# Local mixing one step behind the turning, cross attention with scores two tiles ahead, and shifted norms one step later, announced tile by tile

## What was changed

Local attention keeps two tiles of turned probabilities, and its mixing and its projection out each go one step later, so that the loop has one step more. Cross attention keeps two tiles of probabilities (the second in the buffer of the local values), makes the scores of two tiles before the loop, and takes one step a tile: 7 steps where there were 10. The norm after the shift through DMA comes a step later, which with the loop's step makes a layer two steps longer. Every norm counts up its semaphore for each tile, and TensorE waits for each tile before it turns it; GpSimd, which takes a whole norm, waits for four. A sample's body has 81 steps where it had 80.

```diff
-BODY_STEPS = 8 + LAYERS * (1 + 2 * TILES + 1 + 2 + TILES + 1 + 5) + 7 + 2 * TILES + 2 + 7 + 4
+CROSS_STEPS = 2 + TILES + 1
...
+BODY_STEPS = 8 + LAYERS * (1 + 2 * TILES + 1 + 2 + TILES + 2 + 6) + 7 + CROSS_STEPS + 7 + 4
...
         prob = [w[:, 0:HEADS * CTX].rearrange("p (h k) -> p h k", h=HEADS) for w in work]
+        cprob = [[p, v[:].rearrange("p a n -> p (a n)")[:, 0:HEADS * CTX].rearrange("p (h k) -> p h k", h=HEADS)]
+                 for p, v in zip(prob, v_loc)]
         lprob = [w[:, 0:2 * HEADS * KEYS].rearrange("p (b h k) -> p b h k", b=2, h=HEADS) for w in work]
-        lpt = [w[:, 2 * HEADS * KEYS:3 * HEADS * KEYS].rearrange("p (h q) -> p h q", h=HEADS) for w in work]
+        lpt = [[w[:, 2 * HEADS * KEYS:3 * HEADS * KEYS].rearrange("p (h q) -> p h q", h=HEADS),
+                r[:].rearrange("p a t d -> p (a t d)").rearrange("p (h q) -> p h q", h=HEADS)] for w, r in zip(work, res_nrm)]
...
-                def transpose_tiles(name, src, u):
+                def transpose_tiles(name, src, u, ln=None):

                     bank = act_bank(name)
                     for t in range(TILES):
+                        if ln is not None:
+                            pe.wait_ge(ln_done[u], TILES * ln + t + 1)
                         last = nc.tensor.transpose(bank[:, t * P:(t + 1) * P], src[u][:, t, :], ident[:])
                     last.then_inc(act_filled, 1)

                 def transpose_norm(name, ln, u):
-                    pe.wait_ge(ln_done[u], ln + 1)
-                    transpose_tiles(name, nrm, u)
+                    transpose_tiles(name, nrm, u, ln)
...
                         scores(n, u)
                         yield
-                    for n in range(TILES):
-                        turn_probs(n, u)
+                    for n in range(TILES + 1):
+                        if n < TILES:
+                            turn_probs(n, u)
+                        if n >= 2:
+                            project_out(n - 2, u)
                         if n >= 1:
-                            project_out(n - 1, u)
+                            mix_values(n - 1, u)
                         if n + 2 < TILES:
                             scores(n + 2, u)
-                        mix_values(n, u)
                         yield
...
                         last.then_inc(dve_filled, 1)

-                    for n in range(TILES + 1):
-                        if n >= 1:
-                            ca_mix(n - 1, u)
-                        if n < TILES:
-                            ca_scores(n, u)
-                        yield
+                    for n in range(2):
+                        ca_scores(n, u)
+                        yield
+                    for n in range(TILES):
+                        ca_turn_probs(n, u)
                         if n >= 1:
                             ca_project_out(n - 1, u)
-                        if n < TILES:
-                            ca_turn_probs(n, u)
-                        yield
+                        if n + 2 < TILES:
+                            ca_scores(n + 2, u)
+                        ca_mix(n, u)
+                        yield
+                    ca_project_out(TILES - 1, u)
+                    yield

...
-                    transpose_tiles(("hT_first", u), res, u)
+                    transpose_tiles(("hT_first", u), res, u, LN_XATTN)
...
-                        transpose_tiles(("hTs", l, u), y, u)
+                        transpose_tiles(("hTs", l, u), y, u, LN_OUTER if l == 0 else None)
                         yield
                         yield from local_attention_steps(l, u)
+                        yield
...
                         exp_local(n, u)
                         yield
-                    for n in range(TILES):
-                        take_pt_hi(n, u)
+                    for n in range(TILES + 1):
+                        if n < TILES:
+                            take_pt_hi(n, u)
+                        if n >= 1:
+                            take_out(n - 1, u)
                         if n + 2 < TILES:
                             exp_local(n + 2, u)
-                        take_out(n, u)
                         yield
...
                         copy_bank(("oT_ca", t, u), hT[u][:, 0:2 * P], w=2 * P)

-                    for n in range(TILES + 1):
-                        if n >= 1:
-                            ca_take_out(n - 1, u)
-                        if n < TILES:
-                            ca_exp(n, u)
-                        yield
-                        if n < TILES:
-                            ca_take_ptb(n, u)
-                        yield
+                    for n in range(2):
+                        ca_exp(n, u)
+                        yield
+                    for n in range(TILES):
+                        ca_take_ptb(n, u)
+                        if n + 2 < TILES:
+                            ca_exp(n + 2, u)
+                        ca_take_out(n, u)
+                        yield
+                    yield

...
-                        last = nc.vector.tensor_scalar(dst[u][:, t, :], src[u][:, t, :], mv[u][:, t, 0:1], rstd[u][:, t:t + 1],
-                                                       ALU.subtract, ALU.mult)
-                    last.then_inc(ln_done[u], 1)
+                        nc.vector.tensor_scalar(dst[u][:, t, :], src[u][:, t, :], mv[u][:, t, 0:1], rstd[u][:, t:t + 1],
+                                                ALU.subtract, ALU.mult).then_inc(ln_done[u], 1)
...
-                def divide(u, number):
-                    invert_sums(u, number, 0)
+                def divide(u, t):
+                    number, b = sm_cross(t), t % 2
+                    invert_sums(u, number, b)
                     dve.wait_ge(rinv_ready[u], half_done(number, 1))
-                    some = prob[u][:, HALF:, :]
-                    nc.vector.tensor_tensor(some, some, rinv[u][:, 0, HALF:].unsqueeze(2).to_broadcast([P, HALF, CTX]),
+                    some = cprob[u][b][:, HALF:, :]
+                    nc.vector.tensor_tensor(some, some, rinv[u][:, b, HALF:].unsqueeze(2).to_broadcast([P, HALF, CTX]),
                                             ALU.mult).then_inc(probs_hi_ready[u], 1)
...
                     invert_sums(u, sm_local(l, 0), 0)
                     yield
-                    for n in range(TILES):
-                        take_pt_lo(n, u)
-                        if n >= 1:
-                            add_attention(n - 1, u)
+                    for n in range(TILES + 1):
+                        if n < TILES:
+                            take_pt_lo(n, u)
+                        if n >= 2:
+                            add_attention(n - 2, u)
                         if n + 1 < TILES:
                             invert_sums(u, sm_local(l, n + 1), (n + 1) % 2)
                         if n + 2 < TILES:
...
                         nc.vector.tensor_tensor(y[u][:, t, :], bank[:, 0:D], res[u][:, t, :], ALU.add).then_inc(dve_emptied, 1)

-                    for n in range(TILES + 1):
-                        if n < TILES:
-                            ca_take_scores(n, u)
-                            divide(u, sm_cross(n))
-                        yield
+                    ca_take_scores(0, u)
+                    yield
+                    ca_take_scores(1, u)
+                    divide(u, 0)
+                    yield
+                    for n in range(TILES):
+                        ca_take_pta(n, u)
                         if n >= 1:
                             ca_add(n - 1, u)
-                        if n < TILES:
-                            ca_take_pta(n, u)
-                            yield
+                        if n + 1 < TILES:
+                            divide(u, n + 1)
+                        if n + 2 < TILES:
+                            ca_take_scores(n + 2, u)
+                        yield
+                    ca_add(TILES - 1, u)

...
@@ -1476,7 +1495,7 @@
                       .then_inc(res_ready[u], 1)

                 def scale_norm(ln, u, gain, bias):
-                    pool.wait_ge(ln_done[u], ln + 1)
+                    pool.wait_ge(ln_done[u], TILES * (ln + 1))
                     link(nc.gpsimd.tensor_tensor(res[u][:], nrm[u][:], gain.unsqueeze(1).to_broadcast([P, TILES, D]), ALU.mult))
                     nc.gpsimd.tensor_tensor(res[u][:], res[u][:], bias.unsqueeze(1).to_broadcast([P, TILES, D]), ALU.add)\
                       .then_inc(res_ready[u], 1)
@@ -1489,9 +1508,9 @@
                     nc.gpsimd.tensor_tensor(some, some, by.unsqueeze(2).to_broadcast(list(some.shape)), ALU.mult).then_inc(ready[u], 1)

                 def cross_attention_steps(u):
-                    for t in range(TILES):
-                        divide_half(u, sm_cross(t), 0, prob[u], 0, probs_lo_ready)
-                        yield
+                    yield
+                    for t in range(TILES):
```

(39 more changed lines are left out.)

## What the kernel has to compute

```python
x = x + tanh(g_xattn[0]) * xattn0(layernorm(x), ctx)
x = x + tanh(g_ffn[0]) * local_layers(layernorm(x))
x = x + tanh(g_xattn[1]) * decoder(layernorm(x), ctx)
x = x + tanh(g_ffn[1]) * experts(layernorm(x))

def _layer(x, ...):                     # twice, 8 heads of 64, windows of 64
    q, k, v = split(shift_token(x) @ wqkv, 3)
    q, k = rotary_xpos(l2norm(q) * qs, l2norm(k) * ksc)
    x = x + local_attention(q, k, v) @ wo   # each window and the one before it
    h = layernorm(shift_token(x)) * lg + lb
    a, g = split(h @ w1 + b1, 2)
    return x + (a * gelu(g)) @ w2 + b2

def decoder(tgt, memory, ...):          # 8 heads of 16 in the cross attention
    ...
    a = softmax(einsum('bnhd,bmhd->bhnm', qh, kh) / sqrt(16))   # 512 x 154 a head
    x = _ln(x + einsum('bhnm,bmhd->bnhd', a, vh) @ mha_out_w.T + mha_out_b, ...)
    ...
```

## The kernel as it stood

| what | before |
|---|---|
| median of three runs | 977.48 us |
| the profiled execution's own time, its span | 978.57 us, 976.8 us |
| TensorE matmul busy | 733.9 us, 75% |
| VectorE busy | 561.6 us, 57% |
| ScalarE busy | 539.5 us, 55% |
| GpSimd busy | 300.9 us, 31% |
| granted TensorE clock, mean | 0.868 |
| shares of the chain that ended last | PE 40%, DVE 26%, ACT 22%, POOL 4%, issue 4% |

### One profiled run, no edit

The page is one execution under the profiler, slowest core; times in us unless marked ns, Lnnn a source line. Parts: engine busy times, 40 slices in busy tenths (PEclk is TensorE's granted clock), DMA queues, the critical chain, the costliest instruction groups (busy, mean ns, idle before and its releaser), DMA issues.

```text
span 976.8 us, 15754 instructions
## 1 busy us (share of the span) xinstructions
PE 733.9 (75%) x5368; PEld 479.6 (49%) x5368; DVE 561.6 (57%) x2212; ACT 539.5 (55%) x1347; POOL 300.9 (31%) x296
## 2 busy tenths in 40 slices
PE   5766487868576867577867867876887697878998
PEld 4344355546354655564444544544556455455443
DVE  4785455655565654746864755555665556474543
ACT  4436365565363545435678448577477477754433
POOL 3453313434233122322432523423523312231200
PEclk9877878988787978767999878999898899898999
DMA  8410010110100000021120120130020101102333
GB/s 268 142 39 1 12 39 1 24 27 8 42 1 11 2 1 1 2 74 36 38 71 23 33 60 22 28 82 1 11 60 23 44 22 28 33 12 91 99 103 96
DMA packets 37162, 41.83 MB, mean 43 GB/s; under 512 B 14345, under 2 KB 23771, under 8 KB 36955
## 3 DMA queue, kind: packets, MB, share of 16 engines
q1 hardware_dynamic: 37083, 40.83, 15.0%
HBM read 28.75 MB, written 2.62 MB: 32 GB/s over the span
## 4 chain that ended last, share of the span: by engine, by line
PE 40%; DVE 26%; ACT 22%; POOL 4%; issue 4%; SPq 1%; DMA 1%; DVEq 0%; POOLq 0%; ACTq 0%
ACT work L847 15%; PE act_psum L595 4%; PE moe_psum L605 4%; DVE work L1111 4%; DVE work L1134 3%; PE dve_psum L462 3%; PE dve_psum L431 3%; DVE res_nrm L1089 2%; DVE stats L1080 2%; PE act_psum L696 2%; PE dve_psum L699 2%; PE dve_psum L502 2%; PE act_psum L492 2%; PE act_psum L760 2%; ACT L959 1%
## 5 line engine op out<-in xcount | busy, mean ns | idle before, releaser
L1489 POOL TENSOR_TENSOR work<-work,rinv 128x512 f32<-128x512 f32 (+1 forms) x80 | 84.7, 1076 | 252.6 <-DVE rinv L1098 252.6
L847 ACT ACTIVATE work<-work,nbias,rnorm 128x128 f32<-128x128 f32 x256 | 122.7, 480 | 56.9 <-DVE nbias L1171 56.8
L431 PE MATMUL dve_psum<-wqkv,hTs 128*128 128x512 f32 x128 | 70.3, 676 | 17.7 <-ACT hTs L992 15.9
L1529 POOL TENSOR_TENSOR hT<-hT,work 128x512 f32<-128x512 f32 x32 | 40.6, 1270 | 123.1 <-DVE work L1134 123.0
L830 ACT COPY v_loc<-act_psum 77x512 f32<-77x512 f32 (+2 forms) x72 | 41.8, 582 | 57.2 <-PE act_psum L555 29.7
L1111 DVE CUSTOM_DVE_ANT_0 work<-dve_psum,masks 128x128 f32<-128x128 f32 x256 | 58.6, 284 | 18.4 <-PE dve_psum L462 18.2
L830 ACT COPY hT<-act_psum 128x512 f32<-128x512 f32 (+1 forms) x60 | 31.0, 520 | 68.6 <-PE act_psum L492 36.4
L1130 DVE TENSOR_TENSOR hT<-dve_psum,tab_a 128x512 f32<-128x512 f32 x32 | 22.0, 686 | 80.3 <-ACT res_nrm L858 38.3
L847 ACT ACTIVATE work<-work,nbias 128x154 f32<-128x154 f32 x128 | 52.3, 410 | 23.5 <-DVE nbias L1224 23.5
L492 PE MATMUL act_psum<-work,v_loc 128*64 128x64 f32 x1024 | 44.5, 251 | 25.7 <-DVE work L1177 18.1
L1471 POOL TENSOR_SCALAR rstd<-mv 128x4 f32<-128x4 f32 x36 | 10.1, 280 | 164.6 <-DVE mv L1083 164.6
(11 more groups left out here) (211 smaller groups left out, 1929.1 us busy)
## 6 DMA issues: line engine op xcount, KB each, us to landing
ahead<-cwT_dram SPq DMA_DIRECT2D x128, 64.0 KB, 2.0
v_loc<-v_loc SPq DMA_DIRECT2D x24, 256.0 KB, 3.7
kT<-cwT_dram SPq DMA_DIRECT2D x80, 64.0 KB, 2.0
qT<-cwT_dram SPq DMA_DIRECT2D x48, 64.0 KB, 2.0
wqkv<-in_wqkv_dram SPq DMA_DIRECT2D x2, 768.0 KB
res_nrm<-in_x_dram SPq DMA_DIRECT2D x4, 256.0 KB, 3.1
w_m<-in_w_m_dram SPq DMA_DIRECT2D x1, 1024.0 KB, 8.4
v_loc<-v_loc SPq DMA_DIRECT2D x8, 128.0 KB, 3.1
```

The lines of the kernel that those rows point to most:

```text
L431: nc.tensor.matmul(bank[:], h, attn_w[:, k * INNER:(k + 1) * INNER], start=True, stop=True)\
L847: last = nc.scalar.activation(weights[:, i, :], weights[:, i, :], ACT.Exp, bias=nbias[u][:, b, i:i + 1], scale=scale_of(i), accum_out=sums ...
L1489: nc.gpsimd.tensor_tensor(some, some, by.unsqueeze(2).to_broadcast(list(some.shape)), ALU.mult).then_inc(ready[u], 1)
L1529: nc.gpsimd.tensor_tensor(own, own, partners[u][:, t % 2, k, :], ALU.add).then_inc(turned_ready[u], 1)
```

## A guess before measuring

No engine was taken as full; dependencies that each in-order engine waits out set the end. Gains of 18, 21 and 8 us, 47 us in sum, were discounted to about 37 us, giving 940 us, range 916 to 968.

## Measured

Faster: a run takes 3.7% less time than it did.

The changed kernel takes 939.87 us, the median of four runs (937.33 to 944.34), against 975.7 us for the kernel before beside it: a ratio of 0.9629, with a 95% interval from 0.9587 to 0.967, or 36 us less. All times and ratios are of fast executions, within 1.5% of the fastest of their kernel; only one experiment, the cross attention alone in ten steps, had slower ones, three of ten (976.7 to 980.7 us). The profiled execution took 944.34 us.

A forecast was written before the change was run, and what follows sets the result against it.

The forecast's parts named there:

- local mixing: Local attention: TensorE's waits for the turned tile, 18.1 us, and mixed tile, 19.9 us, go; about half, some 18 us, saved.
- cross attention: Cross attention: exponentials leave the 12.6 us loop between mixings; 63 us over 16 tiles, a third counted, 21 us.
- norms: TensorE's 41.5 us of waits for norms: announcement by tile and later shifted norm give back perhaps a fifth, 8 us.
- cut by a fifth for waits that come up elsewhere: Discount on the whole sum of gains, for waits that come up elsewhere: 47 us becomes about 37 us.
- a layer's two added steps are order, not time: Local layers: moved work costs nothing by itself; instructions stay the same save a few more waits, and added steps cost nothing.
- The danger that the prediction named: Shifted slots' 3.93 us exponential passes meet, one more in each of eight layer runs: about 1,005 us; slower by over 0.5%, 0.09.

## Afterwards

### Why the time was right and the sum behind it was not

The prediction named 940 us, and the kernel takes 939.9. It got there by adding three parts, 18, 21 and 8 us for local mixing, cross attention and norms, cut by a fifth for waits that come up elsewhere. Only one of the three is what it was said to be: alone the parts bring 13, 3 and 2 us, about 18 in all, and the other 18 come only when they stand together, which the prediction did not have. That its sum met the time is luck.

**Local mixing: right.** The claim was that TensorE's waits for the turned and the mixed tile, 18.1 and 19.9 us, go, and that half of them is time: 18 us, some 14 after the cut. With the local mixing a step behind alone, the kernel took 964.5 us, a ratio of 0.9864, 13 us less. Both waits went (2.0 us are left of the second in the changed kernel), and part of them came up in the wait for GpSimd's scaled keys, which grew from 19.9 to 34.6 us.

**Cross attention: the mechanism right, its worth alone too high.** The claim was that the exponentials leave the loop of 12.6 us a tile, for 21 us, some 16 after the cut. They left it: the mixings of the four tiles follow by 9.8, 8.0 and 4.2 us. (A pass of these exponentials takes 3.37 us in the kernel before, not the 3.93 that was put for it.) What TensorE itself waited for in this loop, GpSimd's divided probabilities, the prediction did not name: 34.5 us before, 6.9 after, and already 8.8 with the new cross attention alone. But alone this part took 973.5 us, 0.9969, 3 us less. In its trace TensorE waits 57.0 us instead of 41.5 for norms to turn; with three empty steps added, the same order has 55.6, so this comes with the order and not with the fewer steps. One local layer of the second round, which it doesn't touch, takes 145 us instead of 139, with the granted clock at 0.87 instead of 0.91.

**The step that failed: the parts taken as independent, and "a layer's two added steps are order, not time".** The prediction priced waits one by one and let the number of steps count for nothing, for the cross attention's three fewer too. The runs show otherwise. With three empty steps put behind it, ten as before, the new cross attention is worth about 9 us, both in the kernel before (0.9907, or 0.9945 over all ten of its executions) and in the whole change (0.9745 against 0.9841 without it). With three steps fewer it is worth 3 us in the one, not clearly less than with ten steps (the intervals overlap), and 21 us in the other (0.9629). For the layer's added steps there is only a sign: in the three kernels whose local layer has its old length TensorE waits 18 to 20 us for GpSimd's scaled keys, in the seven whose layer is one or two steps longer 31 to 39 us. An empty step has no instruction, but it decides which step of the other slot and of the postponed experts a stage meets. That this is the cause is argued: no run lengthened a layer alone, or shifted the slots against each other alone.

**Norms: right only beside the rest.** 8 us were counted, 6 after the cut. Alone they cut TensorE's wait for norms from 41.5 to 13.4 us and bring at most 4 us (0.9982, 0.9963 to 1.0), since the wait for the scaled keys grew from 19.9 to 39.3 us meanwhile. On top of the other two parts they bring 10 us by the ratios (0.9730 without them, 0.9629 with), give or take 4, though the wait for norms goes only from 34.2 us to 26.3 there. Why a smaller cut is worth more there isn't shown.

**The main cause of the measured 36 us** is the local mixing a step behind together with the cross attention in seven steps: those two alone took 946.0 us, 0.9730, or 26 us. Of these 13 come with local mixing alone, 3 with cross attention alone, and about 10 only when both are there. The norms bring the other 10 on top. In the profile all of it is TensorE's idle time, which fell by 42 us, from 242.9 to 201.1, while its matmuls were busy for 7.5 us more.

**What the prediction did not price: the clock.** By the mean granted clock of the timed runs, TensorE spent 2 x 976 x (1 - 0.870) = 254 us at 1.2 GHz before and 213 us now. For cross attention alone this is 258 us, for local mixing alone 241, for both together 216: 29 us less than their sum would give (254 + 4 - 13 = 245). What a us at the lower clock costs differs by kernel. In executions of one and the same kernel, the cross attention alone in ten steps, the time went from 961.6 us at 0.885 to 974.6 at 0.871, or 0.36 us for each us at the lower clock (a line through seven executions); for cross attention and norms it was 0.22 (ten executions), and for cross attention alone in seven steps nothing (0.01, ten executions). At 0.36 the 29 us would be worth the 10 that the two parts bring only together. But a dearer clock would show in TensorE's busy time, and there it shows little. In the profiles the pair's span is 8.6 us below the plain sum of the parts (947.9 against 956.5); 3.2 us of this are TensorE's matmul busy time (734.8 against 738.0) and 5.4 its idle time. These are single executions, and no run held the clock and changed nothing else, so it isn't shown how much of the 10 us is the clock; by this reading the larger part is waits.

The danger that the prediction named, that the shifted slots would set exponential passes against each other for 1,005 us (977 us and eight passes of 3.93 us are 1,009), did not come: ScalarE's share of the chain that ended last fell from 22% to 19%.

### What to carry to other kernels

Where engines that each work in a fixed order share two interleaved streams, first take out waits that stand between a result and the next independent work; the local mixing did that and paid alone, 13 us for 38 us of waits removed. A wait that is cut is not yet time: the norms alone cut 28 us of TensorE's waiting and brought at most 4 us, as another wait grew by 19, so look for the wait that grows elsewhere. The number of steps of a stage is a quantity of its own: try each new order with the old number of steps and with fewer, beside the other changes and not alone, since three steps fewer brought nothing with this cross attention alone (by the ratios they cost up to 6 us) and 11 us in the whole change. A sum of parts that comes out right doesn't say that the parts are right.

### What the runs showed of the hardware

Executions of one kernel on one chip were granted different mean TensorE clocks. With the new cross attention alone, given three empty steps to make ten, they went from 0.871 to 0.887, and the times went with them: 974.6 us at 0.871 and 961.6 at 0.885. In its seven steps they did not: of ten executions the longest, 978.1 us, had the highest clock, 0.871. In one local layer, with nearly the same work (885 and 891 matmuls), TensorE's busy time was 106.34 us at a granted clock of 0.94 in the whole change and 116.36 us at 0.87 in the whole change with those three empty steps, which do not touch this layer. So untouched matmuls were dearer at the lower granted clock; that the order of work elsewhere set the clock, and not the chance of one execution each, is not shown.

The Trainium skill, page "TensorE: Matmul & The Clock Gate", section "What's actually happening", says that the default state is throttled and that activity releases the throttle. The traces agree in part: with waits for the turned tile, the mixed tile and norms down from 79.5 us to about 28, TensorE is busy for 79% of the span instead of 75% in the changed kernel, and its mean clock is up from 0.868 to 0.887. But the norms alone also raised it, to 0.880, with TensorE busy for 75% as before, and brought next to no time. A higher mean clock alone doesn't tell that a kernel is faster.
